# Set-up of the first group as steps of its plan, and new orders for every group

## The diff under test

The set-up steps of the first group get places in its plan: the masks (mk.0, mk.1) on VectorE, the folded text weights (tx.0, tx.1) on TensorE and VectorE, and the splits of the weights (wh, wl) on ScalarE, VectorE and GpSimd. On TensorE the first projection q.0 now stands between the two text steps instead of behind both. The low part of the wk3 weights moves from VectorE to GpSimd. The small vectors are loaded ahead of x and context. The context of the next group is loaded once its buffer is free, without waiting for x; from the third group on, each load of 256 KB is made as four loads of 64 KB, each waiting for the one before. The gamma and beta rows are loaded after the loads of the second group, and the feed-forward no longer waits for them. The orders of all five plans and the tables of banks are new (only the head of the first plan is shown).

```diff
     0: {
         "PE": """
-            xT@-900.000 cT@-899.000 q.0@-898.000 vis@-123.302 k.0@-83.649 v.0@-51.015 S.0.0@-34.793
-            shift.0.0.0@-22.811 shift.0.0.1@-10.096 shift.0.0.2@3.701 k3.2@6.424 k3.0@8.847 shift.0.0.3@9.923
...
+            xT@-1900.000 cT@-1899.000 tx.0@-993.832 q.0@-906.333 tx.1@-821.640 k.0@-204.005 vis@-145.605 v.0@-127.794
+            S.0.0@-51.689 shift.0.0.0@-40.691 shift.0.0.1@-37.190 k3.0@-30.612 shift.0.0.2@-5.195 shift.0.0.3@3.987
...
-            c_high@-49.991 qm.0@-17.875 exp.0.0.0@-4.132 exp.0.0.2@4.938 exp.0.0.1@4.939 K3.0@14.223 exp.0.0.3@17.414
...
+            c_high@-896.432 wh.0@-895.385 wh.1@-894.762 qm.0@-894.761 wh.2@-868.546 wh.3@-868.545 wh.4@-868.544
+            exp.0.0.0@-37.042 exp.0.0.1@-22.018 exp.0.0.2@-16.816 exp.0.0.3@7.493 K3.0@19.723 exp.0.1.0@20.235
...
-            xT@-129.595 c_low@-55.548 km.0@-38.096 vis@-35.395 vm.0@-17.757 max.0.0.0@-14.508 max.0.0.1@-14.482
...
+            mk.0@-993.415 mk.1@-905.500 xT@-905.499 tx.0@-898.774 wl.0@-891.584 c_low@-890.553 wl.1@-885.863
+            tx.1@-885.862 km.0@-24.243 vis@-10.321 vm.0@-5.900 max.0.0.0@-5.845 max.0.0.2@-2.993 max.0.0.1@1.725
...
-            xb@-41.554 norm.0.0.0@-41.030 norm.0.0.2@-33.433 norm.0.0.1@-28.049 norm.0.0.3@-14.646 norm.0.1.2@-3.550
...
+            xb@-960.439 wl.0@-874.722 wl.2@-874.721 wl.1@-789.003 norm.0.0.0@-86.969 norm.0.0.2@-37.320
...
+        def landed(group):
+
+            return 16 * (min(group + 1, WHOLE) + CH * max(group + 1 - WHOLE, 0))
...
-            def load(g):
-                rows = x[bass.ds(g * TOK, TOK), :].rearrange("(c p) f -> p c f", p=P)
-                sp.dma_start(x_in[:, :, :], rows).then_inc(x_loaded, 16)
-                rows = ctx_in[bass.ds(g * TOK, TOK), :].rearrange("(c p) f -> p c f", p=P)
-                sp.dma_start(c_in[:, :, :], rows).then_inc(c_loaded, 16)
+            def load(tile, source, loaded, g):
+                if g < WHOLE:
+                    rows = source[bass.ds(g * TOK, TOK), :].rearrange("(c p) f -> p c f", p=P)
+                    sp.dma_start(tile[:, :, :], rows).then_inc(loaded, 16)
+                    return
+                for k in range(CH):
+                    if k:
+                        sp.wait_ge(loaded, landed(g - 1) + 16 * k)
+                    sp.dma_start(tile[:, k, :], source[bass.ds(g * TOK + k * P, P), :]).then_inc(loaded, 16)
...
-            load(0)
             sp.dma_start(vec[:, :], vectors).then_inc(constants_loaded, 16)
+            load(x_in, x, x_loaded, 0)
+            load(c_in, ctx_in, c_loaded, 0)
             sp.dma_start(wt[:, 0:SQ_COLS], weights[:, 0:SQ_COLS]).then_inc(squares_loaded, 16)
             sp.dma_start(first_stage, split_weights[:, 0:FIRST_SPLIT]).then_inc(split_first_loaded, 16)
             sp.dma_start(rest_stage, split_weights[:, FIRST_SPLIT:]).then_inc(split_rest_loaded, 16)
...
-            sp.wait_ge(low_v, 1)
-            sp.dma_start(gamma[:, :], gamma_rows).then_inc(rest_loaded, 16)
-            sp.dma_start(beta[:, :], beta_rows).then_inc(rest_loaded, 16)
 
             for g in range(G):
                 if g + 1 < G:
+                    sp.wait_ge(*cT_filled(g))
+                    load(c_in, ctx_in, c_loaded, g + 1)
                     sp.wait_ge(*xT_filled(g))
-                    sp.wait_ge(*cT_filled(g))
                     sp.wait_ge(*xb_ready(g))
-                    load(g + 1)
+                    load(x_in, x, x_loaded, g + 1)
+                if g == 0:
+                    sp.wait_ge(*low_square_ready(0, 1))
+                    sp.dma_start(gamma[:, :], gamma_rows).then_inc(rest_loaded, 16)
+                    sp.dma_start(beta[:, :], beta_rows).then_inc(rest_loaded, 16)
...
+                elif kind == "tx":
+                    i, = index
+                    if i == 0:
+                        pe.wait_ge(squares_loaded, 16)
+                        nc.tensor.transpose(bank(0, "tx", 0)[:, 0:P], w("WtT"), ident).then_inc(text_filled.sem, 1)
+                    else:
+                        pe.wait_ge(*text_ready(0, 0))
+                        mm(bank(0, "tx", 0)[:, P:2 * P], w_text[:, :], w("WgtT"))
+                        mm(bank(0, "tx", 0)[:, 2 * P:2 * P + 1], w("WgtT"), v("bt"), start=False)
+                        for n, columns in enumerate((bo_columns, g1_columns, b1_columns)):
+                            last = mm(bank(0, "tx", 1)[:, n * P:(n + 1) * P], columns, ident, start=(n == 0))
+                        last.then_inc(text_filled.sem, 1)
...
-            def text_weights():
-
-                pe.wait_ge(squares_loaded, 16)
-                nc.tensor.transpose(text_bank[:, 0:P], w("WtT"), ident).then_inc(text_filled, 1)
-                pe.wait_ge(text_ready, 1)
-                mm(text_bank[:, P:2 * P], w_text[:, :], w("WgtT"))
-                mm(text_bank[:, 2 * P:2 * P + 1], w("WgtT"), v("bt"), start=False)
-                for i, columns in enumerate((bo_columns, g1_columns, b1_columns)):
-                    last = mm(rows_bank[:, i * P:(i + 1) * P], columns, ident, start=(i == 0))
-                last.then_inc(text_filled, 1)
-                pe.wait_ge(text_ready, 2)
-
-            for n, (kind, index, g) in enumerate(PROGRAM["PE"]):
-                if n == 2:
-                    text_weights()
+            for kind, index, g in PROGRAM["PE"]:
                 step(kind, index, g)
...
-            act.wait_ge(split_first_loaded, 16)
-            first = slice(0, FIRST_SPLIT)
-            nc.scalar.activation(w_high[:, first], first_stage, ACT.Identity).then_inc(high_first, 1)
-            act.wait_ge(squares_loaded, 16)
-            for l in range(2):
-                last = nc.scalar.activation(wv_high[:, l, :], w(f"Wv{l}"), ACT.Identity)
-            last.then_inc(high_v, 1)
-            act.wait_ge(constants_done, 2)
...
+                elif kind == "wh":
+
+                    i, = index
+                    if i == 0:
+                        act.wait_ge(split_first_loaded, 16)
+                        nc.scalar.activation(w_high[:, 0:FIRST_SPLIT], first_stage, ACT.Identity).then_inc(high_part_ready.sem, 1)
+                    elif i == 1:
+                        act.wait_ge(squares_loaded, 16)
+                        for l in range(2):
+                            last = nc.scalar.activation(wv_high[:, l, :], w(f"Wv{l}"), ACT.Identity)
+                        last.then_inc(high_part_ready.sem, 1)
+                    else:
                         act.wait_ge(split_rest_loaded, 16)
-                        cols = slice(SPLIT["wk3"], SPLIT["wk3"] + 2 * TOK)
-                        nc.scalar.activation(w_high[:, cols], staged(cols), ACT.Identity).then_inc(high_k3, 1)
+                        cols = PARTS[i - 2]
+                        nc.scalar.activation(w_high[:, cols], staged(cols), ACT.Identity).then_inc(high_part_ready.sem, 1)
                 elif kind == "qm":
                     l, = index
+                    if g == 0:
+                        act.wait_ge(constants_done, 2)
...
-            def low_part(name, high, low):
-                cols = slice(SPLIT[name], SPLIT[name] + 2 * TOK)
-                pool.wait_ge(high, 1)
-                nc.gpsimd.tensor_tensor(w_low[:, cols], staged(cols), w_high[:, cols], ALU.subtract).then_inc(low, 1)
...
-                    if g == 0:
-                        low_part("wv3", high_v3, low_v3)
-                        low_part("wq3", high_q3, low_q3)
+                elif kind == "wl":
+                    i, = index
+                    pool.wait_ge(*high_part_ready(0, i + 2))
+                    nc.gpsimd.tensor_tensor(w_low[:, PARTS[i]], staged(PARTS[i]), w_high[:, PARTS[i]], ALU.subtract)\
+                        .then_inc(low_part_ready.sem, 1)
...
+                elif kind == "mk":
+                    i, = index
+                    if i == 0:
+                        dve.tensor_scalar(first_row[:, :], c("causal", L - 1), -1.0, -1e30, ALU.mult, ALU.add)                            .then_inc(first_row_ready, 1)
+                        for t in range(QUAD):
...
+                elif kind == "wl":
+                    i, = index
+                    dve.wait_ge(*high_part_ready(0, i))
+                    if i == 0:
+                        nc.vector.tensor_tensor(w_low[:, 0:FIRST_SPLIT], first_stage, w_high[:, 0:FIRST_SPLIT], ALU.subtract)\
+                            .then_inc(low_square_ready.sem, 1)
+                    else:
                         for l in range(2):
                             last = nc.vector.tensor_tensor(wv_low[:, l, :], w(f"Wv{l}"), wv_high[:, l, :], ALU.subtract)
-                        last.then_inc(low_v, 1)
-                        dve.wait_ge(high_k3, 1)
-                        cols = slice(SPLIT["wk3"], SPLIT["wk3"] + 2 * TOK)
-                        nc.vector.tensor_tensor(w_low[:, cols], staged(cols), w_high[:, cols], ALU.subtract).then_inc(low_k3, 1)
```

(159 more changed lines are left out.)

533 lines of the change are left out of this document (208 added, 325 removed).

## The program it belongs to

```python
x = _L0_xattn_ref(x, ctx_1024, ctx_1024, ...)   # 16 heads of 8, strictly causal, then relu FFN of 512, two layer norms
x = _L1_xattn_ref(x, ctx_1024, ...)             # 16 heads of 8 against the context, then gelu FFN of 512
x = _L2_xattn_ref(x, ctx_1024, ...)             # pooled context, agreement softmax over tokens, gate, layer norm
x = _L3_xattn_ref(x, ctx_1024, ...)             # rms norm, 16 heads of 64 against the context, output projection
```

## The kernel as it stood

| | us |
|---|---|
| median of 3 runs | 1433.1 |
| lowest and highest run | 1430.34, 1433.47 |
| the profiled execution, its time | 1430.12 |
| its span | 1428.6 |
| TensorE (PE) busy | 1381.6 (97%) |
| VectorE (DVE) busy | 1066.1 (75%) |
| ScalarE (ACT) busy | 957.4 (67%) |
| GpSimd (POOL) busy | 549.0 (38%) |

### One profiled run, no edit

The page is one execution under the profiler, slowest core; times in us unless marked ns, Lnnn a source line. Parts: engine busy times, 40 slices in busy tenths (PEclk is TensorE's granted clock), DMA queues, the critical chain, the costliest instruction groups (busy, mean ns, idle before and its releaser), DMA issues.

```text
span 1428.6 us, 49510 instructions
## 1 busy us (share of the span) xinstructions
PE 1381.6 (97%) x20683; PEld 1058.8 (74%) x20683; DVE 1066.1 (75%) x2651; ACT 957.4 (67%) x1879; POOL 549.0 (38%) x571
## 2 busy tenths in 40 slices
PE   6799999999999999999999999999999999999988
PEld 4467778687787777778777787777778677786756
DVE  7588778686786867678686786867778687786753
ACT  4367666686776767667676776757667576676756
POOL 4143625234252433535234262433535244262412
PEclk9999999999999999999999999999999999999999
DMA  4000000000000000000000000000000000000000
GB/s 151 1 17 3 17 9 4 23 3 17 9 18 8 3 24 2 17 9 3 24 3 17 9 18 9 3 25 2 17 9 2 24 17 2 9 3 9 3 8 10
DMA packets 27802, 20.07 MB, mean 14 GB/s; under 512 B 1088, under 2 KB 27200, under 8 KB 27328
## 3 DMA queue, kind: packets, MB, share of 16 engines
q1 hardware_dynamic: 27584, 16.90, 4.0%
HBM read 12.70 MB, written 4.19 MB: 12 GB/s over the span
## 4 chain that ended last, share of the span: by engine, by line
PE 90%; DVE 5%; issue 2%; ACT 2%; POOL 1%; DMA 0%; SPq 0%; DVEq 0%; ACTq 0%; POOLq 0%
PE bank L755 75%; PE bank L764 15%; DVE negmax L1337 1%; DVE negmax L1489 1%; DVE sums L1495 1%; POOL prob L1195 0%; ACT probT L1074 0%; POOL rstd L1202 0%; DVE z L1406 0%; DVE stats L1391 0%; ACT prob L1142 0%; DMA vec<-in_vectors 0%; ACT prob L1067 0%; DVE sums L1342 0%; DVE half_ctx L1356 0%
## 5 line engine op out<-in xcount | busy, mean ns | idle before, releaser
L1195 POOL TENSOR_TENSOR prob<-prob,rinv 128x512 f32<-128x512 f32 x256 | 266.8, 1063 | 276.2 <-DVE rinv L1344 276.1
L1342 DVE TENSOR_REDUCE sums<-prob 128x8 f32<-128x512 f32 x256 | 169.7, 663 | 88.6 <-ACT prob L1067 88.0
L764 PE MATMUL bank<-cst,prob 128*128 128x128 f32 x1536 | 216.8, 276 | 2.3 <-POOL prob L1222 1.1
L1222 POOL TENSOR_TENSOR prob<-prob,rinv 128x512 f32<-128x512 f32 x128 | 131.8, 1042 | 213.9 <-DVE rinv L1499 213.8
L764 PEld LDWEIGHTS bank<-cst,prob 128*128 128x128 f32 x1536 | 173.3, 141 | 44.1 <-issue 24.8
L1074 ACT ACTIVATE probT<-bank 128x512 f32<-128x512 f32 x256 | 140.1, 610 | 81.9 <-PE bank L764 46.6
L1337 DVE TENSOR_REDUCE negmax<-bank 128x8 bf16<-128x512 f32 x256 | 158.9, 675 | 35.0 <-PE bank L755 34.9
L1067 ACT ACTIVATE prob<-bank 128x512 f32<-128x512 f32 x256 | 147.5, 602 | 43.1 <-PE bank L755 41.7
L1199 POOL TENSOR_TENSOR var_eps<-mv,ln_eps 128x4 f32<-128x4 f32 x48 | 15.9, 331 | 340.6 <-DVE mv L1396 340.6
L755 PE MATMUL bank<-negmax,ident_b 128*128 128x512 bf16 x384 | 132.6, 383 | 3.5 <-DVE negmax L1337 1.9
L755 PEld LDWEIGHTS bank<-wt,Q 128*128 128x128 f32 x1024 | 121.4, 192 | 9.5 <-issue 5.3
(11 more groups left out here) (170 smaller groups left out, 3041.3 us busy)
## 6 DMA issues: line engine op xcount, KB each, us to landing
x_in<-in_x SPq DMA_DIRECT2D x16, 256.0 KB, 3.0
c_in<-in_ctx SPq DMA_DIRECT2D x16, 256.0 KB, 3.7
out<-y SPq DMA_DIRECT2D x16, 256.0 KB, 2.6
Q<-in_split_weights SPq DMA_DIRECT2D x1, 1536.0 KB, 8.5
wt<-in_weights SPq DMA_DIRECT2D x1, 1024.0 KB, 10.3
wt<-in_weights SPq DMA_DIRECT2D x1, 640.0 KB, 5.4
wt<-in_weights SPq DMA_DIRECT2D x4, 128.0 KB, 10.4
cst<-in_constants SPq DMA_DIRECT2D x1, 229.0 KB, 2.7
```

The source lines that it names most:

```text
L764: last = nc.tensor.transpose(o[:, k * P:(k + 1) * P], src(k), ident)
L1195: nc.gpsimd.tensor_tensor(pr, pr, ri, ALU.mult).then_inc(norm_ready.sem, 1)
L1222: nc.gpsimd.tensor_tensor(pr, pr, ri, ALU.mult).then_inc(norm3_ready.sem, 1)
L1342: nc.vector.tensor_reduce(sums[l][:, t, :], prob[l][:, t], AX.X, ALU.add).then_inc(sum_ready.sem, 1)
```

## Timing with the edit

The edit cost 0.91% of the run time.

The changed kernel took 1443.96 us (median of 6 runs, 1441.46 to 1446.72) beside 1431.32 us before: ratio 1.0091, 95% interval 1.0079 to 1.0103. It is slower by about 12.6 us. The profiled execution took 1444.08 us.

The account below looks back on a forecast made before the run. The prediction took TensorE to bound the middle, with little to gain there; about 3 us from the start and nothing to one us from the tail gave a likeliest time of 1429.5 us, range 1423 to 1436.

Parts of the forecast that it names:

- TensorE bounds the middle: Middle groups: TensorE is busy for 85.66 of 86 us, so a new order of steps can give little there.
- The other side: Middle groups: new orders idle TensorE 0.4 us more each, about 6 us over 14 groups, about 1436 us; slower had 0.17.
- The small vectors, loaded ahead of x: Start: TensorE's first product waits until 6.09 us for these vectors; loaded ahead, they land one to two us sooner.
- The projection q.0 near 10 us: Start: placed between the two text steps, q.0 starts near 10 us instead of 15.64 us.
- k.0 and the first scores 3 us sooner: Start: the second text step now stands between q.0 and k.0, so these come about 3 us sooner, not five.
- Three low parts of the weights: Start, GpSimd: xb about 1 us sooner, then 7.0 us of low parts; first normalisation near 23 us, 2.8 us sooner.
- the 3 us of the sum: Start: the total gain expected from the earlier set-up, about 3 us, with GpSimd's steps as confirmation.
- Early or quartered loads give nothing: Loads: earlier or quartered loads win none, as their buffers are free long before they are needed.
- The tail wins nothing to one us: End: TensorE idles 11.5 us of 68 in a chain inside the last groups; gain counted as nothing to one us.

## Review

### Why the prediction was wrong

The prediction was 1429.5 us, the change measured 1443.96 us, against 1431.32 us before. The main cause is one step of GpSimd's order in the middle groups: the step xb of the next group (1.28 us) was placed directly behind rstd.0, whose end also releases the layer-norm step z.0 on VectorE. The two run at the same time, VectorE's step is held up by about 0.96 us, and TensorE, which needs its output, waits up to 0.90 us, eleven times in the 16 groups. With xb alone put back among the normalisations the ratio to before fell from 1.0091 to 1.0038 (about 7.6 us of the loss), and the kernel before with xb alone moved there rose by about 9 us. The second cause is at the start: the transposes of the second group's context (cT) stand ahead of the first scores, and TensorE waits 5.38 us for their load, which gave back what the start was to win. With cT alone put back behind the scores the kernel took 3.4 us less by the times, where the intervals overlap, and the first group was 3.4 us sooner in the trace. With both put back it took 1430.88 us, ratio 0.9990 (0.9978 to 1.0002). Why xb holds up VectorE is argued from the traces below; that it does is shown by moving it alone, in both directions.

- *TensorE bounds the middle, so a new order gives little there.* This is the step that failed. It holds for a gain: only 0.34 us of 86 were idle. But the forecast used it as if the middle could not get worse, and put its loss at nothing. Being busy all the time only says that every chain beside TensorE ends before it is needed; the new order of GpSimd made one of them end 0.9 us late in most groups. One middle group took 86.52 us for 85.42, and 12 us were lost between the first and the last group.
- *The other side: 0.4 us of idle time more in 14 middle groups, 6 us, about 1436 us.* The place and the kind of loss were right, but it was not the forecast, and slower had a chance of 0.17. Its size was less than half of the 1.10 us by which one middle group grew, and no step was named that would cause it. The step stands in the new plan of the middle groups: xb at -27.422, where it had stood at 34.265, which puts it next to rstd.0 (54.171) of the group ahead once a group's shift of 85.718 is added.
- *The small vectors, loaded ahead of x, land one to two us sooner.* VectorE started 2.4 us sooner (3.66 for 6.06 us). TensorE started only 0.27 us sooner (5.82 for 6.09), because it now waits for x itself.
- *The projection q.0 near 10 us, k.0 and the first scores 3 us sooner.* q.0 came at 9.46 us. k.0 came 4.7 us sooner (13.07 for 17.80): this term was too small. The scores came 0.6 us later (21.74 for 21.14), because cT stood in between and TensorE waited 5.38 us for its load. With cT put back they started at 16.00 us.
- *Three low parts of the weights, 7.0 us on GpSimd, then the first normalisation near 23 us: 3 us from the start.* The low parts took 6.95 us and ended at 22.7 us, as worked out. The normalisation came at 26.93 us since the scores were late; with cT put back it came at 22.74 us. With both moves the first group reached its transposes of x2T (a step that every group has once) 2.9 us ahead of the kernel before, near the 3 us of the sum; in the whole change it was 0.9 us behind.
- *Early or quartered loads give nothing, as buffers are free long before they are needed.* From 200 to 1200 us TensorE waits for no load in either kernel, which fits. For the second group it does not hold. Its context was issued from 7.93 us on instead of 19.07 us, yet TensorE could use it only at 20.3 us (22.6 before): it came 2.3 us sooner for an issue that began 11 us sooner, with large weight loads issued ahead of it and the DMA engines busy for 0.94 of the time from 15 to 20 us. The new order has TensorE ask for it at 15 us.
- *The tail wins nothing to one us.* From the last x2T transposes to the end the kernel took 44.6 us for 43.8: 0.8 us more. In the kernels with xb, cT or both moved back this stretch took 43.0 to 45.6 us, so one trace does not tell a difference of that size.

### What to carry to other kernels

A saturated engine bounds what a new order can win, not what it can lose: for each chain that feeds it, list the steps that other engines run beside it, and look for one that was moved next to it. A step without a deadline on GpSimd belongs where VectorE isn't on the way to TensorE; here 1.28 us of work made TensorE wait for nothing in one place and cost about 0.95 us per group in another. And a load that is issued 11 us earlier, with large loads ahead of it, was there only 2.3 us earlier, so an order should not make TensorE wait for such a load before work that is ready.

### What the runs showed of the hardware

Some pairs of a GpSimd operation and a VectorE operation on SBUF held each other up, and others did not. One z operation takes 0.343 us; beside xb, which had started 0.06 us ahead of it, the longest took 1.309 us. In the kernel before with xb alone moved behind rstd.0, xb ended at 454.50 us (453.21 and 1.29). VectorE's operation x2T, which had started at 453.33, ended at 455.05 us, 0.55 us later, near its own length of 0.69 us. The other way round, rstd on GpSimd took 1.53 us in the changed kernel, where an operation of VectorE with two SBUF inputs (0.69 us) had started 0.02 us ahead of it:

```profile
455.68 0.69 DVE L1473 SCALAR_TENSOR_TENSOR room<-room 128x512 f32<-128x512 f32 x1
455.70 1.53 POOL L1219 TENSOR_TENSOR rstd<-var_eps,half 128x4 f32<-128x4 f32 x1
```

In the kernel before, rstd started first, and took 1.02 us. But the same operation of VectorE, started 0.38 us behind it, was not held up either:

```profile
449.46 1.02 POOL L1202 TENSOR_TENSOR rstd<-var_eps,half 128x4 f32<-128x4 f32 x1
...
449.84 0.68 DVE L1447 SCALAR_TENSOR_TENSOR room<-room 128x512 f32<-128x512 f32 x1
...
450.56 0.69 DVE L1449 SCALAR_TENSOR_TENSOR x2T<-room,x1T 128x512 f32<-128x512 f32 x1
```

The Trainium skill, page "SBUF — State Buffer", section "SBUF: two separate sides", says that VectorE and GpSimd share a pair of ports, held for a whole instruction by an exclusive lock, so that the loser fully blocks; on VectorE's side it names operations in a 2-port mode or with two SBUF inputs. The trace agrees for x2T beside xb: x2T has two inputs in SBUF and lost 1.03 us to an xb of 1.29 us. It does not agree for the last pair: the operation at 449.84 us has two SBUF inputs as well, and took 0.68 us inside rstd's 1.02 us, where that rule would have it blocked until 450.48 us. The measurement decides: xb on 128x512 elements held VectorE up, rstd on 128x4 did not, and why is open. That z, with one tensor input, runs in such a mode no row here shows by itself; its delay of 0.96 us fits it.

The load of the second group's context, 256 KB, showed what the loads ahead of it can cost. In the changed kernel it took 4.71 us to issue (from 7.93 us) and 12.4 us until TensorE could use it (20.3); the DMA engines were busy for 0.94 of the time from 15 to 20 us. The same load in the kernel before was issued at 19.07 us, behind a stretch from 15 to 20 us in which they were busy for 0.30; it took 0.51 us to issue and was used 3.55 us later (22.62).
